# Layer 1's edge attention by strips of five destination tiles, with sources on partitions

### What does this kernel compute?

```python
def _gat_conv(x, W, a_src, a_dst, b, src, dst, n):
    xw = x @ W
    e = jax.nn.leaky_relu((xw @ a_src)[src] + (xw @ a_dst)[dst], 0.2)
    m = jax.ops.segment_max(e, dst, num_segments=n)
    ex = jnp.exp(e - m[dst])
    s = jax.ops.segment_sum(ex, dst, num_segments=n)
    alpha = ex / (s[dst] + 1e-16)
    agg = jax.ops.segment_sum(alpha[:, None] * xw[src], dst, num_segments=n)
    return agg + b

x = jax.nn.relu(_gcn_conv(event_emb, W1, b1, src, dst, n))
x = jax.nn.relu(_gat_conv(x, W2, att_src, att_dst, b2, src, dst, n))
```

### Which lines change?

Five destination tiles form a strip. In a step the kernel takes one tile of 125 sources (partitions) against the strip's 625 destinations, so 5 strips give 125 steps, and the five 125x125 blocks are the products' left operands as they are. The source's score is a value per partition; the destination's shifts are a row, made on all partitions by multiplying ones with a diagonal matrix on TensorE, copied by ScalarE into `rows`. The larger of the two exponents is taken first (0.8 x source score + row, against the other row), then one exponential is taken, capped at 1 and multiplied by the counts. `Y` gets a 257th column of ones, so that each product also gives the sum. The maxima are still searched with destinations on partitions, from the other copy of the counts, in two halves a tile, one strip ahead; both copies are loaded. ScalarE makes the mask. GpSimd adds the own loops and makes the diagonals. The bias moves into `Y`, and `middle` also computes `AT_SRC`, each tile's source scores as a column. The inverse of the sum and the relu are applied by ScalarE at the end of a strip. What is removed in `gat` is the listing above; the diff below shows what stands in its place.

```diff
--- before
+++ after
@@ middle: vector @@
-                    v.tensor_scalar(K.Y[:, y, :], ps_y[0:ROWS, 0:C], 0.0, None, ALU.add)
+                    dve.wait_ge(y_bias_in, 16 + START)
+                    v.tensor_tensor(K.Y[:, y, :], ps_y[0:ROWS, 0:C], y_bias[:], ALU.add)
+                    v.tensor_tensor_reduce(out=prod[:], in0=ps_y[0:ROWS, 0:C], in1=at_src[0:ROWS, :], scale=1.0,
+                                           scalar=0.0, op0=ALU.mult, op1=ALU.add, accum_out=K.AT_SRC[:, y:y + 1])
@@ gat @@
+STRIPS, STRIP = 5, 5
+SWIDE = STRIP * ROWS
+HALVES = ((0, 1625), (1625, NODES))
+    STEPS = STRIPS * TILES
+    HALF = len(HALVES)
+    FINDS = {0: 0, 2: 1, 3: 2, 5: 3, 7: 4, 8: 5, 10: 6, 12: 7, 13: 8, 15: 9}
+    AHEAD, RING_B, BANKS_O = 3, 5, 7
...
+        def cols(s):
+            return slice(s * STRIP, (s + 1) * STRIP)
+        @block.sync
+        def _(sp):
+            def count_tile(t):
+                sp.wait_ge(masked, (t - 2) * HALF + START)
+                rows_dma(sp, cnt[t % 3], K.adj_t[t:t + 1].rearrange("t p n -> (t p) n"), arrived[t % 3])
+            def strip_tiles(s):
+                if s >= 2:
+                    sp.wait_ge(p_ready, (s - 1) * TILES + START)
+                for i in range(STRIP):
+                    t = s * STRIP + i
+                    rows_dma(sp, strip[s % 2][:, i, :], K.adj[t:t + 1].rearrange("t p n -> (t p) n"), strip_in[s % 2])
+            for t in (3, 4):
+                count_tile(t)
+            strip_tiles(0)
+            for t in (5, 6, 7):
+                count_tile(t)
+            strip_tiles(1)
+            for s in range(1, STRIPS):
+                for t in range(s * STRIP + 3, min((s + 1) * STRIP + 3, TILES)):
+                    count_tile(t)
+                if s + 1 < STRIPS:
+                    strip_tiles(s + 1)
+            g = nc.gpsimd
+            def own_loops(s):
+                pool.wait_ge(strip_in[s % 2], (s // 2 + 1) * STRIP * 32 + START)
+                for i in range(STRIP):
+                    t = s * STRIP + i
+                    own = strip[s % 2][:, i, t * ROWS:(t + 1) * ROWS]
+                    g.tensor_tensor(own, own, K.ident_b[0:ROWS, 0:ROWS], ALU.add).then_inc(own_added, 1)
+            def diagonals(s):
+                pool.wait_ge(shifts_ready, s + 1 + START)
+                for i in range(STRIP):
+                    t = s * STRIP + i
+                    if t >= 2:
+                        pool.wait_ge(row_done, t - 1 + START)
+                    g.tensor_tensor(diag[t % 2], K.ident_f[0:ROWS, 0:ROWS].unsqueeze(1).broadcast_to([ROWS, 2, ROWS]),
+                                    shifts[:, t, :].unsqueeze(2).broadcast_to([ROWS, 2, ROWS]),
+                                    ALU.mult).then_inc(diag_ready, 1)
+            for s in range(STRIPS):
+                if s == 0:
+                    diagonals(0)
+                    own_loops(0)
+                else:
+                    own_loops(s)
+                    diagonals(s)
...
+            def find(k):
+                t, h = divmod(k, HALF)
+                lo, hi = HALVES[h]
+                dve.wait_ge(masked, k + 1 + START)
+                v.tensor_tensor_reduce(out=absent[t % 2][:, lo:hi], in0=K.SRC[:, lo:hi], in1=absent[t % 2][:, lo:hi],
+                                       scale=1.0, scalar=-3e38, op0=ALU.subtract, op1=ALU.max,
+                                       accum_out=greatest[:, h, t:t + 1]).then_inc(found, 1)
+            def make_shifts(s):
+                v.tensor_tensor(top[:], greatest[:, 0, cols(s)], greatest[:, 1, cols(s)], ALU.max)
+                v.tensor_tensor(top[:], top[:], K.AT_SRC[:, cols(s)], ALU.max)
+                dve.drain()
+                v.tensor_tensor(top[:], top[:], K.AT_DST[:, cols(s)], ALU.add)
+                dve.drain()
+                v.scalar_tensor_tensor(low[:], top[:], 0.2, top[:], ALU.mult, ALU.max)
+                dve.drain()
+                v.tensor_tensor(shifts[:, cols(s), 0], K.AT_DST[:, cols(s)], low[:], ALU.subtract)
+                v.scalar_tensor_tensor(shifts[:, cols(s), 1], K.AT_DST[:, cols(s)], 0.2, low[:], ALU.mult,
+                                       ALU.subtract).then_inc(shifts_ready, 1)
+            def exponents(n):
+                s, u = divmod(n, TILES)
+                if u == 0:
+                    dve.wait_ge(row_copied, (s + 1) * STRIP + START)
+                if n >= RING_B:
+                    old, of = divmod(n - RING_B, TILES)
+                    if of == TILES - 1:
+                        dve.wait_ge(o_done, (old + 1) * STRIP + START)
+                    else:
+                        dve.wait_ge(p_used, n - RING_B + 1 - old + START)
+                v.scalar_tensor_tensor(prob[n % RING_B][:].rearrange("p a d -> p (a d)"), rows[s % 2][:, 0, :],
+                                       src8[:, u:u + 1], rows[s % 2][:, 1, :], ALU.add, ALU.max).then_inc(t_ready, 1)
+            def weigh(n):
+                s, u = divmod(n, TILES)
+                if u == 0:
+                    dve.wait_ge(own_added, (s + 1) * STRIP + START)
+                dve.wait_ge(exped, n + 1 + START)
+                b = prob[n % RING_B]
+                v.scalar_tensor_tensor(b[:], b[:], 1.0, strip[s % 2][:, :, u * ROWS:(u + 1) * ROWS], ALU.min,
+                                       ALU.mult).then_inc(p_ready, 1)
+            def invert(s, lo, hi):
+                a, z = s * STRIP + lo, s * STRIP + hi
+                dve.wait_ge(o_done, z + START)
+                for t in range(a, z):
+                    v.tensor_scalar(inv[:, t:t + 1], ps_o[t % BANKS_O][0:ROWS, C:C + 1], 1e-16, None, ALU.add)
+                dve.drain()
+                v.reciprocal(inv[:, a:z], inv[:, a:z]).then_inc(inv_ready, 1)
             def add(t):
+                dve.wait_ge(out_read, t + 1 + START)
+                v.tensor_tensor(K.X[:, t, :], acc[t % 4], K.X[:, t, :], ALU.add).then_inc(added, 1)
+            v.memset(far[:], 1e30).then_inc(far_ready, 1)
+            v.memset(K.Y_ones[:, :, C:C + 1], 1.0)
+            v.tensor_scalar(src8[:], K.AT_SRC[:], 0.8, None, ALU.mult)
+            v.tensor_scalar(src2[:], K.AT_SRC[:], 0.2, None, ALU.mult)
+            for k in range(STRIP * HALF):
+                find(k)
+            make_shifts(0)
+            exponents(0)
+            exponents(1)
+            for n in range(STEPS):
+                s, u = divmod(n, TILES)
+                if n + 2 < STEPS:
+                    exponents(n + 2)
+                weigh(n)
+                if s >= 1:
+                    if u == 1:
+                        invert(s - 1, 0, 3)
+                    elif u == 2:
+                        invert(s - 1, 3, 5)
+                    elif 4 <= u < 4 + STRIP:
+                        add((s - 1) * STRIP + u - 4)
+                if s + 1 < STRIPS:
+                    if u in FINDS:
+                        find((s + 1) * STRIP * HALF + FINDS[u])
+                    if u == 15:
+                        make_shifts(s + 1)
+            invert(STRIPS - 1, 0, 3)
+            invert(STRIPS - 1, 3, 5)
+            for i in range(STRIP):
+                add((STRIPS - 1) * STRIP + i)
...
         @block.scalar
         def _(act):
...
+            def mask(k):
+                t, h = divmod(k, HALF)
+                lo, hi = HALVES[h]
+                if t >= 3 and h == 0:
+                    act.wait_ge(arrived[t % 3], (t // 3) * 32 + START)
+                if t >= 2:
+                    act.wait_ge(found, k - 2 * HALF + 1 + START)
+                nc.scalar.activation(absent[t % 2][:, lo:hi], cnt[t % 3][:, lo:hi], ACT.Relu, bias=far[:],
+                                     scale=-1e30).then_inc(masked, 1)
+            def row_copy(t):
+                s, i = divmod(t, STRIP)
+                act.wait_ge(row_done, t + 1 + START)
+                nc.scalar.activation(rows[s % 2][:, :, i * ROWS:(i + 1) * ROWS],
+                                     ps_r[0:ROWS, t % 2 * 256:t % 2 * 256 + 250].rearrange("p (a d) -> p a d", a=2),
+                                     ACT.Copy).then_inc(row_copied, 1)
+            def exponential(n):
+                s, u = divmod(n, TILES)
+                act.wait_ge(t_ready, n + 1 + START)
+                b = prob[n % RING_B][:].rearrange("p a d -> p (a d)")
+                nc.scalar.activation(b, b, ACT.Exp, bias=src2[:, u:u + 1]).then_inc(exped, 1)
+            def result(t):
+                s, i = divmod(t, STRIP)
+                act.wait_ge(inv_ready, s * 2 + (2 if i >= 3 else 1) + START)
+                if t >= 4:
+                    act.wait_ge(added, t - 3 + START)
+                nc.scalar.activation(acc[t % 4], ps_o[t % BANKS_O][0:ROWS, 0:C], ACT.Relu,
+                                     scale=inv[:, t:t + 1]).then_inc(out_read, 1)
+            act.wait_ge(far_ready, 1 + START)
+            for k in range(STRIP * HALF + AHEAD):
+                mask(k)
+            for t in range(STRIP):
+                row_copy(t)
```

(150 more changed lines are left out.)

### Where does the old version spend its time?

One profiled execution on the slowest core, in us unless ns is written; L12 is line 12 of the kernel. 1 busy time (PEld: TensorE's weight loads), 2 busy tenths in 40 slices (PEclk: granted clock), 3 DMA queues, 4 the chain that ended last, 5 costly groups with the idle time before them and its releaser, 6 DMA issues. The chain is left out here.

```text
span 2208.2 us, 41304 instructions
## 1 busy us (share of the span) xinstructions
PE 1941.1 (88%) x11982; PEld 1625.8 (74%) x11982; DVE 1457.2 (66%) x3655; ACT 1108.9 (50%) x2190; POOL 491.4 (22%) x541
## 2 busy tenths in 40 slices
PE   5978988889866579995899999699999858999998
PEld 3556767667644479994558888588888747999997
DVE  3779999788668655553655433899999564444443
ACT  3546666657746536662545444566666212333332
POOL 1101111158503235553200000000000003454443
PEclk9999999989975589997999999899999859999999
DMA  3024343410675112226204332222220373533232
GB/s 87 0 63 129 126 142 127 142 30 1 149 191 191 40 41 69 71 69 142 53 0 123 96 87 64 61 62 57 57 57 28 100 248 97 154 78 76 48 48 34
DMA packets 90536, 189.74 MB, mean 86 GB/s; under 512 B 14117, under 2 KB 58304, under 8 KB 90442
## 3 DMA queue, kind: packets, MB, share of 16 engines
q1 hardware_dynamic: 72778, 157.19, 24.5%
q0 software_dynamic: 17664, 31.47, 6.8%
HBM read 124.10 MB, written 64.52 MB: 85 GB/s over the span
## 5 line engine op out<-in xcount | busy, mean ns | idle before, releaser
L2334 PEld LDWEIGHTS experts_ps_h<-experts_xt,experts_up 128*128 128x128 f32 x2944 | 353.1, 195 | 10.2 <-issue 3.3
L2334 PE MATMUL experts_ps_h<-experts_xt,experts_up 128*128 128x128 f32 x2944 | 354.4, 278 | 3.0 <-DVE experts_xt L2456 1.8
L2936 PE MATMUL gat_ps_o<-Y,QT 125*125 125x256 f32 x1250 | 273.9, 379 | 0.0
L2936 PEld LDWEIGHTS gat_ps_o<-Y,QT 125*125 125x125 f32 x1250 | 232.8, 188 | 33.7
L2394 ACT ACTIVATE experts_down<-down 128x1024 f32 (+1 forms) x120 | 138.8, 1157 | 175.3 <-DVE experts_out L2444 77.3
L2346 PE MATMUL experts_ps_o<-experts_down,experts_hid 128*128 128x256 f32 x960 | 226.8, 380 | 0.0
L1294 PE MATMUL adj_ps_w<-adj_one_k,adj_one_s 128*125 128x500 bf16 x1000 | 174.2, 303 | 36.7 <-DVE adj_one_k L1214 28.1
L2426 DVE COPY experts_up<-up 128x1024 f32 (+1 forms) x184 | 123.2, 699 | 108.9 <-issue 70.3
L2346 PEld LDWEIGHTS experts_ps_o<-experts_down,experts_hid 128*128 128x128 f32 x960 | 173.3, 190 | 18.6
L2293 POOL DMA_INDIRECT experts_rows<-expert_rows,slot_src x120 | 120.6, 1005 | 175.2 <-POOLq L2061 89.0
L2598 PE MATMUL mid_ps_g<-Yp,mid_wide 125*125 125x512 f32 x625 | 159.3, 405 | 0.0
(11 more groups left out here) (431 smaller groups left out, 3852.9 us busy)
## 6 DMA issues: line engine op xcount, KB each, us to landing
adjacency<-adj_tile SPq DMA_DIRECT2D x25, 683.6 KB
adjacency_t<-adj_tile_t SPq DMA_DIRECT2D x25, 683.6 KB
XN<-adjacency SPq DMA_DIRECT2D x25, 683.6 KB
XN<-adjacency_t SPq DMA_DIRECT2D x25, 683.6 KB
up<-in_L_ffn_w SPq DMA_DIRECT2D x32, 512.0 KB
QT<-adjacency_t SPq DMA_DIRECT2D x12, 683.6 KB
down<-in_L_ffn_w SPq DMA_DIRECT2D x16, 512.0 KB
adj_in<-adjacency_t SPq DMA_DIRECT2D x7, 683.6 KB
```

Source lines behind the costliest of these rows:

```text
L2334: last = nc.tensor.matmul(ps[:, h * 128:(h + 1) * 128], w[:, k * H + h * 128:k * H + (h + 1) * 128], xt[b][:, k, :], start=(k == 0), stop= ...
L2936: last = nc.tensor.matmul(ps_o[b][0:ROWS, 0:C], prob_t[:, s * ROWS:(s + 1) * ROWS], K.Y[:, s, :], start=(s == 0), stop=(s == TILES - 1))
```

### How long did it take before?

| | before |
|---|---|
| time, median of 3 runs | 2209.23 us (2205.57 to 2210.25) |
| profiled execution, its own time | 2209.91 us |
| its span | 2208.2 us |
| busy over the span: PE, DVE, ACT, POOL | 88%, 66%, 50%, 22% |
| `gat`, from its first VectorE instruction to the first of `route` | 1387.94 to 1748.43 us |
| first transpose of `gat` on TensorE | 1406.59 us |
| 1400 to 1410 us: PE busy, DVE busy, granted clock | 3.41, 9.70 us, 0.50 |
| 1500 to 1600 us: PE, DVE, ACT busy, granted clock | 100.00, 95.60, 63.01 us, 1.00 |
| 1500 to 1600 us: moved by DMA | 63 GB/s |

### What was expected?

It took VectorE, then TensorE, to pace strips 0 to 3: 41 + 2 + 4 x 65 + 55 + 4 + 1 = 363 us against 360.5, perhaps 365 with late count tiles. Forecast 2214 us, range 2188 to 2234.

### Faster or slower?

Run time went up by 4.3%.

The changed kernel took 2302.35 us (median of 4 runs, 2302.03 to 2307.14), against 2208.37 us for the kernel before beside it: 94 us slower, ratio 1.043 (95% interval 1.0418 to 1.0443). The stages ahead of the edge attention stayed as they were; the stage itself grew from 360.5 us to 453.3 us (first VectorE instruction at 1386.94, first instruction of `route` at 1840.23 us).

A forecast was written before the change was run, and what follows sets the result against it.

The forecast's parts named there:

- TensorE bounds the stage before: Edge attention before the change: TensorE starts 18.7 us in, then never idles, at 13.5 us a destination tile.
- VectorE's passes: Added VectorE passes of 625 columns in the edge attention: about 0.73 us each in a row, 1.46 us a step.
- VectorE sets the pace in the first sixteen steps of a strip, where the searches are: First sixteen steps of a strip, with ten searches: VectorE needs some 43 us where TensorE needs 35.
- After them TensorE sets the pace for 22 us, so strips take 65 us: Rest of a strip after the searches: TensorE paces 22 us; strips 0 to 3 take about 65 us each, not 57.
- The lead: The three steps of lead the ring allows, mostly given up at the strip's end, where VectorE waits for TensorE's inversions.
- The change of strip: End of a strip: VectorE waits for TensorE to invert the sums; the last strip's output takes 4 us.
- The clock: Low clock counted only at the start of TensorE's work, as 2 us.
- The start: Before the first product: searches, masks waiting for count tile 6, and row copies; TensorE starts near 41 us, not 18.7.
- A late count tile as 2 to 3 us more: A count tile late behind the next strip's load may add 1 us in three strips: 365 us, not 363.

### Why was the prediction wrong?

The kernel took 94 us more, where 5 more had been forecast and at most 26 allowed for (2214 us, 2188 to 2234). The main cause is one place in ScalarE's program: in steps 17 to 21 of each of the first four strips it copies a row of the next strip straight behind the exponential of its own step. TensorE makes that row only after that step's products, so the next exponential waits for them, and the weights, which three engines make ahead of TensorE elsewhere, are made one step at a time. With the five copies three steps later, and nothing else changed, the kernel took 2238.51 us instead of 2302.35: 64 of the 94 us. One step later gave 2242.01 us. With the copies left where they were and all searches of the later strips left out the kernel still took 2259.33 us, its 20 copies still waited 121.2 us (118.9 with the searches), and its strips took 75 us where the moved copies alone gave 71 to 73. So the load of VectorE was not the main reason.

- **TensorE bounds the stage before: right.** It had no idle time behind its start, and the transposes (74.5 us) did leave.
- **VectorE's passes: right in size.** Forecast 1.46 us for the two passes of a step; they started 0.78 and 0.72 us apart, 1.50 us. A single pass of 625 columns took 0.80 to 0.87 us. The Trainium skill, in "VectorE: DVE Perf Modes", section "The TRN2 errata", gives (N+151)/0.96 ns for an f32 `tensor_tensor` add of N columns, by which a pass of 625 would take an estimated 808 ns. The passes here are `scalar_tensor_tensor`: the trace agrees for the weighing (median 804 ns) and has 866 ns for the exponents.
- **VectorE sets the pace in the first sixteen steps of a strip, where the searches are: right.** In the first strip it was busy for 42.0 of the 42.4 us from the first product on, in which TensorE did sixteen steps; 43 us had been forecast. The terms given for that figure (16 x 1.46, ten searches of 1.83 and 4 us) add up to 46; of the 4 us the first strip has only the shifts.
- **After them TensorE sets the pace for 22 us, so strips take 65 us: the step that failed.** It counted the row matmuls as 2.2 us of TensorE's work and their copies on ScalarE as nothing, without a reason. The lead was expected to be lost at the strip's end; it was lost at step 17. Rows stood 4.9 to 6.6 us apart, where products and row need 2.6, and strips took 88 to 89 us. From the first product to the first inversion in the last strip 350 us passed, where 262 (2 + 4 x 65) had been forecast: 88 of the 90 us by which the stage exceeded the forecast. ScalarE was busy for 189 of 452 us: its load was no limit, its order was. With the copies three steps later strips took 70.7 to 72.9 us, and with the results of the strip before read together as well 65.5 to 66.7: the size forecast for them holds for an order that this kernel did not have.
- **The change of strip: missed.** The forecast saw VectorE wait for the inversion, but not that ScalarE read the results that free TensorE's banks one a step, with a mask and an exponential between. Reading the first three together, on top of the moved copies, made the kernel 19.4 us faster (2239.33 to 2219.92 us).
- **The clock: missed as a second price of waiting.** In steps 17 to 21 the granted clock averaged 0.81, with stretches at the lower of its two levels (1.2 GHz, not 2.4), and a step's ten half-passes (two records for each of its five products) took 4.12 us, not 2.43. The same 1250 half-passes were busy 322.1 us here and 294.5 us with the copies moved, so 28 of the 64 us were clock. The Trainium skill, "TensorE: Matmul & The Clock Gate", section "What's actually happening", says that the throttled state is the default and activity releases it; the trace agrees: the clock stood at 1.00 in 40 us without a gap, and fell where TensorE waited 2 us before each step, though not at once: the first such step of the first strip still took 2.43 us.
- **The start: nearly right.** Forecast 41 us to the first product, measured 45.7 (18.7 before). The load was what held ScalarE, as forecast, though the wait was for count tile 5 (15.4 us), the tile before the one named. Nine tiles are 7.0 MB, not 6.8, which is no more than 1 us. Letting the row copies go ahead of that wait gave 6.9 us back (2239.33 to 2232.45).
- **A late count tile as 2 to 3 us more: wrong in the one order tested.** ScalarE waited up to 9.3 us for such a tile, 19.1 us in all. With the copies three steps later these waits came to 22.2 us, and loading the tile first changed nothing (2239.33 against 2238.51 us).

What is left of the loss, 12 us at the best kernel's 2219.92 us, was not tried further, nor were the results together and the row copies ahead of the masks at the start put into one kernel. By the trace the later start alone (27 us in the changed kernel) is more than that.

### What carries over to other kernels?

When an engine does work for two stages of a pipeline, ask of each wait in its program what else stands behind it: a 0.38 us copy that waits for the newest work of a downstream engine takes the lead away from the whole pipeline. Put it some steps behind the instruction that feeds it, and when the bottleneck engine waits for buffers to come free, read them out back to back. A sum of busy times per engine cannot show either; write down the ring of who waits for whom in one step, and add it up.

### What did the runs show that was not expected?

The clock added to the price of waiting: of 64 us won by moving the row copies, only 36 were idle time of TensorE and 28 were its own instructions becoming shorter. And with the copies moved, waits of ScalarE for transfers of up to 8.1 us, 22.2 us in sum, cost nothing that could be measured, while a chain of 0.38 and 0.81 us instructions had cost 64.
